# Softmax ahead of the transposes with values stationary in a 16-head wide attention, two heads in one narrow mixing tile, and a new instruction order

## The diff under test

In the wide attention VectorE makes only the negated maximum of each head; ScalarE then takes the exponential of each head straight from the scores, with that maximum as its bias, and sums it in the same instruction; VectorE multiplies by the reciprocal of the sum; the transposes then move finished probabilities, which ScalarE copies out. The factor 1/8 of the scores moves into the copy of the queries. The values (64 columns of a head) are stationary in the mixing, which leaves its output already transposed, so the eight transposes of the output and its normalisation on VectorE are gone. In the narrow attentions the values of two heads are packed into 32 columns by two matmuls that accumulate into one PSUM tile, so that the raw output is half as wide, and two transposes instead of four bring it back. The four `ORDER` strings are new.

```diff
 # ScalarE
                 def o_raw(a, half):
-                    act.activation(oraw[s][:, 256 * half:256 * half + 256].rearrange("p (i t) -> p i t", i=2),
-                                   banks[s][:, :].rearrange("p (i t) -> p i t", i=2)[:, :, 0:T], ACT.Copy)\
+                    act.activation(oraw[s][:, T * half:T * half + T], b[s][0][:, 0:T], ACT.Copy)\
...
-                    act.activation(wq[s], banks[s][:, :], ACT.Copy).then_inc(ev["lqs"][s], 1)
-
-                def wide_o_out():
-                    act.wait_ge(ev["oflip3"][s], nth(n, "oflip3"))
-                    act.activation(woT[s], banks[s][:, :], ACT.Copy).then_inc(ev["oT3"][s], 1)
+                    act.activation(wq[s], banks[s][:, :], ACT.Copy, scale=LHD ** -0.5).then_inc(ev["lqs"][s], 1)
+
+                def wide_exps(half, quarter):
+                    act.wait_ge(ev["highest3"][s], nth(n, "highest3", half))
+                    for i in (2 * quarter, 2 * quarter + 1):
+                        h, at = 8 * half + i, C * (i % 4)
+                        ins = act.activation(shifted[s][:, C * i:C * i + C], b[s][i // 4][:, at:at + C], ACT.Exp,
+                                             bias=top[s][:, h:h + 1], accum_out=rsum[s][:, h:h + 1])
+                    if quarter == 3:
+                        ins.then_inc(ev["exped3"][s], 1)
...
+                def wide_probs(half):
+                    act.wait_ge(ev["flipped3"][s], nth(n, "flipped3", half))
+                    act.activation(probs[s][0:C, :], banks[s][0:C, :], ACT.Copy).then_inc(ev["probs3"][s], 1)
+
+                def wide_o_out(half):
+                    act.wait_ge(ev["mixed3"][s], nth(n, "mixed3", half))
+                    act.activation(woT[s][:, 512 * half:512 * half + 512], b[s][0], ACT.Copy).then_inc(ev["oT3"][s], 1)
 # VectorE
-                def wide_norm(half):
-
-                    dve.wait_ge(ev["mixed3"][s], nth(n, "mixed3", half))
-                    o4 = banks[s][:, :].rearrange("p (e c) -> p e c", e=2)[:, :, 0:4 * (LHD + 1)]\
-                        .rearrange("p e (c d) -> p e c d", d=LHD + 1)
-                    total = rsum[s][:, 8 * half:8 * half + 8].rearrange("p (e c) -> p e c", e=2)
-                    link(dve.reciprocal(total, o4[:, :, :, LHD]))
-                    dve.tensor_tensor(wo[s][:, 512 * half:512 * half + 512].rearrange("p (c e d) -> p e c d", c=4, e=2),
-                                      o4[:, :, :, 0:LHD], total.unsqueeze(3).to_broadcast([128, 2, 4, LHD]), ALU.mult)\
-                        .then_inc(ev["onorm3"][s], 1)
+                def wide_max(half):
+
+                    dve.wait_ge(ev["scores3"][s], nth(n, "scores3", half))
+                    sc = banks[s][:, :].rearrange("p (i c) -> p i c", i=2)[:, :, 0:4 * C]\
+                        .rearrange("p i (j t) -> p i j t", j=4)
+                    dve.tensor_reduce(top[s][:, 8 * half:8 * half + 8].rearrange("p (i j) -> p i j", i=2), sc, AX.X, ALU.max,
+                                      negate=True).then_inc(ev["highest3"][s], 1)
+
+                def wide_soft(half):
+
+                    dve.wait_ge(ev["exped3"][s], nth(n, "exped3", half))
+                    total = rsum[s][:, 8 * half:8 * half + 8]
+                    link(dve.reciprocal(total, total))
+                    exped = shifted[s][:, 0:8 * C].rearrange("p (h t) -> p h t", h=8)
+                    dve.tensor_tensor(exped, exped, total.unsqueeze(2).to_broadcast([128, 8, C]), ALU.mult)\
+                        .then_inc(ev["soft3"][s], 1)
 # TensorE
                 def mix(a, keys, half):
-                    for i in range(2):
+                    for r in range(2):
                         for j in range(4):
-                            h = 8 * half + 4 * i + j
-                            last = pe.matmul(b[s][i][VW * j:VW * j + VW, 0:T], vv[s][0:keys, VW * h:VW * h + VW],
-                                             probs[s][0:keys, T * (4 * i + j):T * (4 * i + j) + T], start=True, stop=True)
+                            h = 8 * half + 2 * j + r
+                            last = pe.matmul(b[s][0][VW * j:VW * j + VW, 0:T],
+                                             vv[s][0:keys, VW * h - VW // 2 * r:VW * h - VW // 2 * r + VW],
+                                             probs[s][0:keys, T * (2 * j + r):T * (2 * j + r) + T], start=(r == 0), stop=(r == 1))
...
                 def o_back(a):
                     pe.wait_ge(ev[f"oraw{a}"][s], nth(n, f"oraw{a}", 1))
-                    for i in range(4):
+                    for i in range(2):
...
                 def wide_mix(half):
-                    for e in range(2):
-                        for c in range(4):
+                    for c in range(4):
+                        for e in range(2):
                             h = 8 * half + 2 * c + e
-                            last = pe.matmul(b[s][e][:, (LHD + 1) * c:(LHD + 1) * c + LHD + 1],
-                                             probs[s][0:C, 512 * e + T * c:512 * e + T * c + T],
-                                             lv[s][0:C, (LHD + 1) * h:(LHD + 1) * h + LHD + 1], start=True, stop=True)
+                            last = pe.matmul(b[s][0][LHD * e:LHD * e + LHD, T * c:T * c + T], lv[s][0:C, LHD * h:LHD * h + LHD],
+                                             probs[s][0:C, 512 * e + T * c:512 * e + T * c + T], start=True, stop=True)
...
-                def wide_flip():
-                    pe.wait_ge(ev["onorm3"][s], nth(n, "onorm3", 1))
-                    for c in range(8):
-                        last = pe.transpose(b[s][c // 4][:, 128 * (c % 4):128 * (c % 4) + 128],
-                                            wo[s][:, 128 * c:128 * c + 128], ident)
-                    last.then_inc(ev["oflip3"][s], 1)
```

More of the change, by code:

```diff
@@ L68 @@
             "xT4", "gate_exp", *attention(2, "q", "v", "probs", "oraw", "probs", "oraw", "oT"),
-            "xT5", "lqs", "probs3", "probs3", "oT3", "xT6", "flg", "fT", "fact"],
+            "xT5", "lqs", *attention(3, *2 * ("exped", "probs", "oT")), "xT6", "flg", "fT", "fact"],
     "dve": ["var0", *attention(0, "kx", "shifted", "shifted", "onorm"), "x_taken",
@@ L73 @@
             "inner", "lks", "inner", "inner", "var3", "var4", "kx2", "key_gate", *attention(2, "shifted", "shifted", "onorm"),
-            "var5", *attention(3, "shifted", "onorm", "shifted", "onorm"), "var6", "fchosen", "var7"],
+            "var5", *attention(3, *2 * ("highest", "soft")), "var6", "fchosen", "var7"],
     "pe": ["xflip0", "qkv0", *attention(0, *2 * ("scores", "flipped", "mixed"), "oflip", "oflip", "y"),
@@ L78 @@
            "xflip4", "qkv2", *attention(2, *2 * ("scores", "flipped", "mixed"), "oflip", "oflip", "y"),
-           "xflip5", "lq", *attention(3, *2 * ("scores", "flipped", "mixed"), "oflip", "y"),
+           "xflip5", "lq", *attention(3, *2 * ("scores", "flipped", "mixed"), "y"),
            "xflip6", "flogits", "fflip", "fh", "fy"],
@@ L95 @@
     "pool":
-        "021301230123001000021112302321321213323301230011232000312112233301230123000101021102301232132123233301230011"
-        "223000311122233301230123001011102021320012312323323301230101232000311122233301230123000011012021132013122332"
-        "323301230101223311002233",
+        "013201230102000000111113211202222323133333020000131111202222310333032010000023111111123022222323133330320000"
+        "131111202222310333032010000023111111123022222233133333020000131111202222310333032010000023111111123202222233"
@@ L99 @@
+        "133333020131002232321133",
     "act":
[L100 to L103, removed]
@@ L115 @@
-    "pe":
[L116 to L125, removed]
+        "001011333222010132023010212012030311122002113001021303213102000023023010211110133121202221020022330012030313"
@@ new lines @@
+        "303310130311200001032102120001012021011132213210330211112330122122032323020021132230013233312030301110233002"
+        "331120021301301202201131322010001030200131220132122331121321311202312323000213233222123302023313300203131331"
+        "003331130000231021012200010120210111232123013302111123032222102133230002123122300133323120303011130322003112"
+        "030213013012022103113220100010032010312201321322311213213011223123200301233223221233200233313002031313310330"
+        "311300002103120212000101202011112321023130321112133021222013232300012232213001323331320300111332002011200332"
@@ new lines @@
+        "130130120220131122031000103020013212103212332112132130112232132013002323322212330202331330020313133103330101"
+        "30002130210122001001220110112321321033021111233012222013232131222323223133323231233332333333",
+    "dve":
+        "012301012323012030012011122013201203331002300011200030102211010100101010203012221022110212331021112303330021"
+        "332213023221302312011320331333213002223103123200011323300123031112203010012013022213301211200130000210000331"
+        "320220231102310011201300121031223033102222131211121320132112330200313322103332323221302312011320331323300132"
```

(60 more changed lines are left out.)

12 lines of the change are left out of this document (1 added, 11 removed).

## The computation

```python
q = (x @ w_q).reshape(B, Sq, 16, 64).transpose(0, 2, 1, 3)          # Sq = 128, w_q 128 x 1024
k = (context @ w_k).reshape(B, Skv, 16, 64).transpose(0, 2, 1, 3)   # Skv = 120, w_k 96 x 1024
v = (context @ w_v).reshape(B, Skv, 16, 64).transpose(0, 2, 1, 3)
sim = jnp.einsum('bhid,bhjd->bhij', q, k) * 64 ** -0.5
attn = jax.nn.softmax(sim, axis=-1)
out = jnp.einsum('bhij,bhjd->bhid', attn, v)
return out.transpose(0, 2, 1, 3).reshape(B, Sq, 1024) @ w_o + b_o
```

## The kernel as it stood

| What | Value |
| --- | --- |
| median of three executions | 1029.66 us |
| the profiled execution | 1027.05 us, its span 1025.2 us |
| PE busy (matmul) | 967.7 us, 94% |
| VectorE (DVE) busy | 692.2 us, 68% |
| ScalarE (ACT) busy | 413.8 us, 40% |
| GpSimd (POOL) busy | 302.0 us, 29% |
| share of PE in the chain that ended last | 76% (DVE 10%, POOL 6%, ACT 5%) |
| granted TensorE clock, mean | 0.984 |

### Its profile

One profiled execution on the slowest core, in us unless ns is written; L12 is line 12 of the kernel. 1 busy time (PEld: TensorE's weight loads), 2 busy tenths in 40 slices (PEclk: granted clock), 3 DMA queues, 4 the chain that ended last, 5 costly groups with the idle time before them and its releaser, 6 DMA issues.

```text
span 1025.2 us, 21129 instructions
## 1 busy us (share of the span) xinstructions
PE 967.7 (94%) x8688; PEld 782.5 (76%) x8688; DVE 692.2 (68%) x1992; ACT 413.8 (40%) x836; POOL 302.0 (29%) x580
## 2 busy tenths in 40 slices
PE   6999898999999999899999999899999989989997
PEld 3568884799766897589966699558995669946996
DVE  5886887664477688866367677776636766887642
ACT  2447304433345732443334561343333455143331
POOL 4112153103611226121541113611063112451125
PEclk9999999999999999999999999899999999999999
DMA  6300000000000000000000000000000000000000
GB/s 188 152 7 2 2 3 6 2 1 1 11 7 6 2 1 6 3 2 1 4 9 9 4 2 2 8 1 2 1 7 7 1 1 2 2 1 2 2 2 11
DMA packets 7712, 12.29 MB, mean 12 GB/s; under 512 B 2272, under 2 KB 6496, under 8 KB 7136
## 3 DMA queue, kind: packets, MB, share of 16 engines
q1 hardware_dynamic: 7616, 10.95, 3.3%
HBM read 9.89 MB, written 1.05 MB: 11 GB/s over the span
## 4 chain that ended last, share of the span: by engine, by line
PE 76%; DVE 10%; POOL 6%; ACT 5%; issue 2%; POOLq 0%; DVEq 0%; ACTq 0%
PE banks L832 10%; PE banks L815 8%; PE banks L945 6%; PE banks L906 5%; PE banks L990 4%; PE banks L841 4%; PE banks L875 4%; PE banks L980 3%; PE banks L954 3%; PE banks L1023 3%; PE banks L823 3%; PE banks L968 3%; DVE big L573 3%; DVE top L572 3%; PE banks L937 3%
## 5 line engine op out<-in xcount | busy, mean ns | idle before, releaser
L572 DVE TENSOR_REDUCE top<-banks 128x8 f32<-128x960 f32 (+1 forms) x128 | 151.8, 1186 | 90.8 <-PE banks L823 40.4
L311 POOL TENSOR_TENSOR rstd<-mean_var,powers 128x1 f32<-128x1 f32 x128 | 24.6, 192 | 510.7 <-DVE mean_var L547 510.6
L389 ACT ACTIVATE big<-banks 120x1024 f32<-120x1024 f32 (+1 forms) x128 | 130.2, 1022 | 107.4 <-PE banks L832 106.9
L573 DVE TENSOR_TENSOR big<-banks,top 128x960 f32<-128x960 f32 (+1 forms) x128 | 152.5, 1191 | 4.4
L832 PE MATMUL banks<-const,big 128*120 128x128 f32 (+1 forms) x1024 | 135.8, 277 | 3.9 <-DVE big L573 3.3
L832 PEld LDWEIGHTS banks<-const,big 128*120 128x120 f32 (+1 forms) x1024 | 114.6, 141 | 17.6 <-DVE big L573 9.9
L815 PE MATMUL banks<-extra,q_heads 32*128 32x512 f32 (+1 forms) x384 | 105.6, 642 | 5.5 <-ACT v_ones L383 2.3
L312 POOL TENSOR_TENSOR rstd<-rstd,powers 128x1 f32<-128x1 f32 x128 | 73.1, 571 | 10.0
L906 PEld LDWEIGHTS banks<-xT,weights 128*128 128x128 f32 x512 | 68.5, 195 | 2.2
L906 PE MATMUL banks<-xT,weights 128*128 128x128 f32 x512 | 68.5, 278 | 0.0
L841 PE MATMUL banks<-big,v_ones 128*32 128x128 f32 (+1 forms) x1536 | 60.8, 278 | 8.2 <-ACT big L389 8.0
(11 more groups left out here) (189 smaller groups left out, 1823.1 us busy)
## 6 DMA issues: line engine op xcount, KB each, us to landing
weights<-weights_dram SPq DMA_DIRECT2D x1, 2048.0 KB, 16.5
weights<-weights_dram SPq DMA_DIRECT2D x1, 1801.0 KB, 10.7
weights<-weights_dram SPq DMA_DIRECT2D x1, 1410.0 KB, 19.6
x_in<-x_dram SPq DMA_DIRECT2D x16, 64.0 KB, 1.9
out_dram<-xl SPq DMA_DIRECT2D x16, 64.0 KB, 1.5
raw_rows<-rows_dram SPq DMA_DIRECT2D x3, 256.2 KB, 5.7
ctx_in<-ctx_dram SPq DMA_DIRECT2D x16, 45.5 KB
const<-c_dram SPq DMA_DIRECT2D x1, 512.0 KB, 11.5
```

Of the source, the lines that this page charges most:

```text
L389: act.activation(probs[s][0:keys, :], banks[s][0:keys, :], ACT.Exp, scale=scale)\
L572: link(dve.tensor_reduce(largest, sc, AX.X, ALU.max))
L573: dve.tensor_tensor(shifted[s][:, 0:8 * keys].rearrange("p (i j t) -> p i j t", i=2, j=4), sc, largest.unsqueeze(3).to_broadcast([128, 2, ...
```

## Timing with the edit

The edit hardly moved the run time (+0.5%).

| | before | after |
| --- | --- | --- |
| median, 20 executions each | 1028.07 us | 1032.79 us |
| ratio after to before | | 1.005 (95% interval 1.0034 to 1.0066) |
| span of the profiled execution | 1025.2 us | 1032.0 us |
| PE busy | 967.7 us | 949.2 us |
| PE idle (span less busy) | 57.6 us | 82.7 us |

A forecast was written before the change was run, and what follows sets the result against it. The prediction took TensorE as the bound, busy for 967.7 of 1025.2 us. It summed savings of 16.9 + 13 + 24 = 54 us, then 1029.7 - 54 + 4 = 980 us, and predicted 979 us, 80% between 963 and 1000.

The forecast's parts named there:

- the new chain and the end: Wide attention's serial exponentials lengthen an item's chain by about 4 us net, and the end grows; 4 us given back.
- wide output's transposes: On TensorE, the 128 transposes of the wide output go, saving 16.9 us.
- the narrow transposes: On TensorE, half of the 192 transposes of the narrow raw outputs go, saving 13 us of 30.3.
- the wide mixing: On TensorE, 512 matmuls at 72 ns, two heads side by side: 37 us for 61.3, saving 24 us.
- what TensorE no longer does should come off the end: Mixing steps have almost no idle time before them, so TensorE's 54 us should shorten the kernel if other engines feed it.
- What is added lies beside the path: Exponentials and reading of sums add 119 us on ScalarE, to about 530; VectorE about 665; other three slots should cover most.
- The strongest way to the other side: New order makes TensorE stand at wide exponentials, 3.7 us in 32 halves, 118 us against 54: 1094 us; slower given 0.03.

## Afterwards

### Why the prediction was wrong

**The main cause.** TensorE's work alone was not what set the time, although it was busy for 94% of the span. The change takes 54 us off TensorE, and most of that turns into waits of TensorE and into a lower granted clock. With exactly these savings put into the old kernel, in the old order and with the softmax of before (only its division by the sums left out), it took 1009.9 us against 1027.3: 18 us of 54 arrived, and its profiled execution had 20.0 us more idle time and paid 11.5 us more for the clock than that of the kernel before. The longer softmax chain of the wide attention, together with the new order, then cost the rest, from 1010 to 1033 us, most of it in the last 90 us. The forecast of 980 us thus missed by 36 us of savings that didn't arrive, and by 19 us because it put the new chain and the end at 4 us where they cost 23. (The two make 55, the miss is 53: the forecast started from a median of 1029.7 us, and more executions put it at 1028.1.)

**The account.** Take half of TensorE's busy time in low-clock stretches as what the clock costs (at 0.5 the same matmuls take twice as long); the span is then busy time at full clock, plus that cost, plus idle time (us):

| kernel (profiled execution) | span | busy, at full clock | cost of low clock | idle |
| --- | --- | --- | --- | --- |
| before | 1025.2 | 954.5 | 13.1 | 57.6 |
| narrow change alone | 1019.5 | 947.3 | 11.3 | 60.9 |
| all TensorE savings, old softmax and order | 1013.2 | 911.0 | 24.6 | 77.6 |
| the change | 1032.0 | 916.2 | 33.1 | 82.7 |
| the change, waits filled | 1023.7 | 939.8 | 24.6 | 59.3 |

From before to the change: 38.3 less work, 20.0 more for the clock, 25.1 more idle time, together 6.8 us more. (The row of the savings alone is from the slowest of its four executions, at a mean clock of 0.973 against 0.977 to 0.981, so its cost of low clock is on the high side.)

**The sizes of the savings were right.** The prediction summed 16.9 + 13 + 24 = 54 us for the wide output's transposes, the narrow transposes and the wide mixing. The groups of the two traces give 16.9 + 10.8 + 26.3 = 54.0. Two heads of 64 stationary columns do run side by side: 512 records in 35.0 us, 68 ns each, forecast at 72.

**The step that failed** is "what TensorE no longer does should come off the end", drawn from a busy share of 94% and hardly any idle time before the mixing steps (6.1 us before the narrow ones). The profile before had three signs against it. Matmul ends are modelled: a record of the large groups lasts 278 ns, but eight in a row take 1.05 us, so that each starts some 112 ns behind the one before it, and each place where TensorE runs dry counts some 165 ns as busy. The chain that ended last is only 76% TensorE, and 21% is VectorE, GpSimd and ScalarE: an item's own path leaves TensorE again and again, and with four items in fixed orders the others don't always cover it. And the steady part (280 to 800 us) had 19 us idle already, in 70 intervals of at most 1.2 us over a dozen kinds of step. There, when steps of TensorE get shorter, the next item's input is no earlier. With the savings alone, TensorE's waits at the layer norms rose from 10.8 to 19.3 us and those at the score transposes from 3.3 to 10.7, at steps that were not changed.

**Where the waits and the clock lie.** Idle time plus the cost of low clock, by stretch of the profiled executions (us):

| kernel | first 40 us | from there to 90 us before the end | last 90 us |
| --- | --- | --- | --- |
| before | 9.9 | 39.5 + 13.1 | 8.1 + 0.0 |
| all TensorE savings, old softmax and order | 10.1 | 55.2 + 24.6 | 12.3 + 0.0 |
| the change | 8.8 | 50.2 + 28.3 | 23.6 + 4.7 |

In the long middle the change loses 26 us more than the kernel before, and the savings alone, with the old softmax, as much (27 us). That this part of the change's loss comes from the shorter TensorE work is inferred from the equal size; the waits don't lie at the same steps. The last 90 us make the rest. There the change loses 20 us and the savings alone 4, so of the 19 us between the spans of those two kernels 16 lie at the end. The end isn't long because of the operations of the softmax chain themselves: of the 23.6 us idle there, TensorE waits 2.3 us for the product and the copy of the probabilities. The kernel with one exponential in place of eight loses 28.2 us in its last 90 and the one without table loads 27.4, against 28.3. The loss lies where one item is left: in its last 27 us the change has 14.4 us idle and pays 3.0 for the clock, the kernel with the savings alone has 7.4 idle and pays nothing (in both, 6 us lie behind the last matmul). There TensorE has only the last item, in its layer norm, its routing and its expert layer, while before the last four items went through them nearly together: they end between 1016.7 and 1023.2 us, those of the change at 980.8, 1020.4, 1020.8 and 1030.0.

**The clock was left out of the sum.** The granted clock sits at half for 31.9 us of the span before and for 75.3 after. Across 23 executions of the kernel before on one chip, the span runs from 1019.7 us at a mean clock of 0.993 to 1029.0 at 0.981, a slope of 8 us per 0.01; the change's 20 executions lie at 0.960 to 0.970 (mean 0.967) against 0.981 to 0.993 (mean 0.987), which by that slope is worth an estimated 16 us. Taking the work off TensorE is enough to lower the clock: with the savings alone, in the old order, the four executions lie at 0.973 to 0.981. In the change, the low stretches fall behind stretches where TensorE had short waits (2.24 us busy of 3.4 at 506 us), and 8 of 18 within 5 us behind the norms of the expert layer, with 2 moving columns a matmul. Filling 55 waits of the new kernel with 406 useless matmuls took the low-clock time from 75.3 to 53.9 us and the median from 1032.8 to 1027.8 us, which is 2.6 us by the ratios to the kernel before. The Trainium skill, TensorE: Matmul & The Clock Gate, section "A second HAM failure mode: psum-queue depth-cycling", tells of a kernel in which frequent micro-idles between groups of matmuls make the clock go back and forth between full and half; this trace agrees in part: between 280 and 800 us no idle interval of TensorE is longer than 1.1 us, and the clock falls 9 times, 5 times behind a stretch that was 62 to 72% busy; the other 4 follow stretches without idle time, of which that section doesn't tell.

**"What is added lies beside the path"** was right of the single parts and wrong of the whole. One exponential in place of the eight of a half made the new kernel no faster (1037.1 us; the eight in a row had taken 2.86 us, forecast at 3.7), and without 63 of its 64 table loads it took 1028.7 us. The Trainium skill, ScalarE: Activation LUTs, section "What ACT_TABLE_LOAD costs", puts a switch at 1283 ns for the load and about as much again for a drain. The trace has 1283 ns for each load but no such drain: in the kernel before, the next operation of ScalarE starts 11 or 12 ns behind the load in 33 of 35 cases, and a load starts as little as 17 ns behind the operation ahead of it. But the chain maximum, exponentials, reciprocal, product ahead of the transposes is serial, and in the old order TensorE waited 75.1 us for it, up to 4.8 us at a time (the new code in the old order took 1109.6 us). The new order takes nearly all of that away (1.1 us is left). It runs the items 26 to 38 us apart instead of 3 to 10, which fits that, and so does the lone last item, but no run changed the spacing by itself. The prediction gave back 4 us for the chain and the end; in medians they cost 23 us.

**The strongest way to the other side** named in the prediction was the new order standing at the exponentials, with 1094 us. That is near what the new code does in the old order (1109.6 us, of which 75.1 are waits for the product, not 118); in the order that came with it those waits are almost gone.

**What stays open.** Of the 54 us, the busy time at full clock shows only 38. Places with idle time rose from 139 to 176, at some 165 ns of modelled end each an estimated 6 us of it; the rest, about 10 us, is not settled. How much of the 23 us would go with a better order for the same code, or if the exponentials were shorter and the order made anew for them, wasn't tried. The filled kernel and the change were not measured side by side, each only beside the kernel before, and the intervals of the two ratios overlap; the mean granted clock, 0.970 to 0.975 in the 12 executions of the one and 0.960 to 0.970 in the 20 of the other, is the firmer evidence.

### What to carry to other kernels

A TensorE that is 94% busy by the records is not yet a bound: look at its share of the chain that ended last, and at whether its short waits are spread over many steps; here a third of what was taken off it arrived. In a kernel with fixed orders and several items in flight, a saving is only worth what the other items' inputs can follow, and an order that hides a longer serial chain on the side engines can cost at the end: here the items were set apart, and the last one had nobody to cover its steps. Check the granted clock before and after: work taken off TensorE that turns into short waits can cost its clock.

### What the runs showed of the hardware

The granted clock fell to half (1.2 of 2.4 GHz) 9 times between 280 and 800 us of the kernel after, where no idle interval of TensorE was longer than 1.1 us, 4 of them behind fully busy stretches, with 15 or 16 matmul records of 2 moving columns in the 5 us ahead. Among 23 executions of the unchanged kernel before, the spread goes almost wholly with the clock: 1019.7 to 1029.0 us as the mean clock goes from 0.993 to 0.981. Adding 406 bfloat16 matmuls whose results nobody reads, started 55 to 56 ns apart where TensorE waited anyway, raised the mean clock from 0.967 to 0.973 and made the kernel no slower. After a table load of 1283 ns ScalarE goes on within 11 or 12 ns.
